# Local attention: the scores of four parts on four 32-row strips at once, with six probability buffers

**Profiler page.** One profiled execution on the slowest core, in us unless ns is written; L12 is line 12 of the kernel. 1 busy time (PEld: TensorE's weight loads), 2 busy tenths in 40 slices (PEclk: granted clock), 3 DMA queues, 4 the chain that ended last, 5 costly groups with the idle time before them and its releaser, 6 DMA issues. The chain is left out here.

```text
span 1381.6 us, 18606 instructions
## 1 busy us (share of the span) xinstructions
PE 947.0 (69%) x5933; PEld 729.4 (53%) x5933; DVE 764.1 (55%) x2045; ACT 502.0 (36%) x1205; POOL 438.0 (32%) x579
## 2 busy tenths in 40 slices
PE   3179999983884899988649473663905429995266
PEld 3147777773563577676527352442403329994144
DVE  6823323225336577665444757886887603335886
ACT  2144555431341566767314232331831002113232
POOL 3312222221652323222136302443030767002443
PEclk8679999995896999999769787795955559996697
DMA  2099700001111000000111100000005563500000
GB/s 69 2 304 138 96 1 1 1 0 35 47 39 31 1 1 1 1 1 1 31 41 49 47 1 1 1 1 0 1 1 141 134 159 82 164 24 0 0 9 23
DMA packets 102831, 58.03 MB, mean 42 GB/s; under 512 B 30225, under 2 KB 95889, under 8 KB 102609
## 3 DMA queue, kind: packets, MB, share of 16 engines
q1 hardware_dynamic: 99792, 50.81, 16.5%
q0 software_dynamic: 2944, 6.04, 1.7%
HBM read 35.89 MB, written 20.94 MB: 41 GB/s over the span
## 5 line engine op out<-in xcount | busy, mean ns | idle before, releaser
L823 POOL TENSOR_SCALAR_AFFINE_SELECT cha_pr<-cha_pr 128x256 f32<-128x256 f32 x128 | 52.8, 413 | 171.6 <-ACT cha_pr L971 171.6
L1213 POOL TENSOR_TENSOR at_qkT<-at_part 128x512 f32<-128x512 f32 x48 | 61.0, 1271 | 143.7 <-DVE at_part L1280 143.7
L1017 DVE RECIPROCAL cha_rden<-cha_ps_o 128x4 f32<-128x4 f32 x64 | 11.7, 183 | 157.6 <-PE cha_ps_o L888 157.6
L1308 DVE TENSOR_REDUCE at_negm<-at_ps_s 128x1 f32<-128x256 f32 (+1 forms) x144 | 45.8, 360 | 79.7 <-PE at_ps_s L1159 74.3
L1238 ACT ACTIVATE at_pr<-at_ps_s,at_negm 128x256 f32<-128x256 f32 (+1 forms) x144 | 60.3, 425 | 77.9 <-DVE at_negm L1308 58.2
L971 ACT ACTIVATE cha_pr<-cha_ps_s 128x384 f32<-128x384 f32 x128 | 62.2, 487 | 48.4 <-PE cha_ps_s L870 48.4
L1155 PE MATMUL at_ps_s<-at_qkT 128*128 128x256 f32 (+1 forms) x288 | 67.7, 345 | 0.0
L886 PE MATMUL cha_ps_o<-cha_V,cha_pr 128*128 128x128 f32 x256 | 63.5, 330 | 2.2 <-POOL cha_pr L823 2.2
L427 POOL DMA_INDIRECT moe_xs<-x_rows,m_source x46 | 44.5, 966 | 60.9 <-POOLq L69 47.5
L1182 PE MATMUL at_ps_o<-at_V,at_prT 128*128 128x128 f32 x448 | 61.7, 275 | 0.0
L518 ACT ACTIVATE moe_h<-moe_hb 128x512 f32<-128x512 f32 x46 | 29.0, 630 | 82.0 <-DVE moe_hb L549 81.9
(11 more groups left out here) (427 smaller groups left out, 2754.2 us busy)
## 6 DMA issues: line engine op xcount, KB each, us to landing
inverse_planes<-all_zeros SPq DMA_DIRECT2D x1, 8256.0 KB, 64.9
dlr_inverse<-inverse_planes SPq DMA_DIRECT2D x32, 256.0 KB, 4.3
dlr_spread<-decay_rows SPq DMA_DIRECT2D x16, 256.0 KB, 3.9
lt_planes<-all_xnT SPq DMA_DIRECT2D x16, 256.0 KB, 2.5
dlr_lower<-lt_planes SPq DMA_DIRECT2D x16, 256.0 KB, 3.3
early_W<-in_L_ffn_W SPq DMA_DIRECT2D x1, 2048.0 KB, 11.0
early_b<-in_L_ffn_b SPq DMA_DIRECT2D x1, 2048.0 KB, 15.5
x_rows<-all_xn SPq DMA_DIRECT2D x8, 256.0 KB, 2.3
```

Of the source, the lines that this page charges most:

```text
L823: nc.gpsimd.affine_select(out=diag, in_=diag, compare_op=ALU.is_ge, fill=0.0, base=0, pattern=[[0, 2], [1, P]], channel_multiplier=-1).the ...
L1213: nc.gpsimd.tensor_tensor(qkT[:, b % NBUF, 2 * c:2 * c + u, :].rearrange("p u t -> p (u t)"), part[:, i % 2, 0, 0:u * T], part[:, i % 2, 1 ...
L1308: ins = nc.vector.tensor_reduce(negm[:, k, j:j + 1], ps_s[:, i % 2, span(j)], AX, ALU.max, negate=True)
```

**Old kernel.**

| what | before |
|---|---|
| median of 3 runs | 1386.08 us (1385.86 to 1389.03) |
| the profiled execution | 1383.53 us, its span 1381.6 us |
| TensorE (PE) busy over the span | 947.0 us (69%) |
| VectorE (DVE), ScalarE (ACT), GpSimd (POOL) busy | 764.1, 502.0, 438.0 us |
| first and last mask of the local attention | 84.3 and 296.5 us |

**Reference program.**

```python
Q = _normalize((x @ W_q.T).reshape(b, t, N_HEADS, D_HEAD))      # N_HEADS = 16, D_HEAD = 4
K = _normalize((x @ W_k.T).reshape(b, t, N_HEADS, D_HEAD))
V = (x @ W_v.T).reshape(b, t, N_HEADS, D_VALUE)                 # D_VALUE = 64
Qn = _normalize(jnp.einsum('bthd,hde->bthe', Q, W_nudge))
scores = jnp.einsum('bqhd,bkhd->bhqk', Qn, K) * SCALE
...
scores = scores + k_bonus.transpose(0, 2, 1)[:, :, None, :]
causal = jnp.triu(jnp.ones((t, t), dtype=bool), k=1)
scores = jnp.where(causal[None, None], -jnp.inf, scores)
attn = jax.nn.softmax(scores, axis=-1)
out = jnp.einsum('bhqk,bkhv->bqhv', attn, V).reshape(b, t, N_HEADS * D_VALUE)
return out @ W_out.T
```

**Patch.** The scores of four heads are issued together, one head on each 32-row strip and into its own PSUM bank: first the four matmuls of 256 columns, then the four of 128. They wait until the exponentials of all earlier heads are done. The ring of probabilities has six tiles instead of three, and the values matmuls come three heads after, instead of two. The score banks grow from three to four, and the turning tile shrinks from two banks to one, so each turn waits until ScalarE has copied the turn before it.

```diff
--- before.py
+++ after.py
@@ -764,7 +764,8 @@
     K_LOW, K_MID, K_HIGH = slice(0, 1), slice(1, 6, 4), slice(2, 5)
     with ExitStack() as ctx:
         s = Scope(nc, ctx, "cha")
-        SR = 3
+        SR = 6
+        VALUES_LAG = 3
         wide = a.wide
         wideT = s.sb("wideT", [P, 2, 2, HG, T], BF16)
         rest = s.sb("rest", [P, TB, 2 * H_ * DH])
@@ -776,10 +777,10 @@
         rden = s.sb("rden", [P, 2, TB, 2])
         o = s.sb("o", [P, 2, TB, H_ * DV])
         oT = s.sb("oT", [P, 8, T])
-        ps_s = s.ps("ps_s", [P, SR, 512])
+        ps_s = s.ps("ps_s", [P, GR, 512])
         o_banks = s.ps("ps_o", [P, 2, 512])
         ps_o = [o_banks[:, k, :].rearrange("p (j h v) -> p j h v", j=TB, h=2) for k in range(2)]
-        ps_t = s.ps("ps_t", [P, 2, 512])
+        ps_t = s.ps("ps_t", [P, 512])
         ps_v = s.ps("ps_v", [P, 512])
         PAIRS = H_ // 2
         (widened, w_turned, w_stored, v_ready, v_stored, scored, expd, masked, summed, o_ready,
@@ -835,13 +836,13 @@
                 qk, j = divmod(u, TB)
                 i = NW * b + u
 
-                if i >= 2:
-                    pe.wait_ge(w_stored, i - 1)
-                if b >= 3 and u < 2:
-                    pe.wait_ge(o_stored, NO * (b - 3) + u + 3)
+                if i:
+                    pe.wait_ge(w_stored, i)
+                if b >= 3 and u == 0:
+                    pe.wait_ge(o_stored, NO * (b - 2))
                 for t in range(HG):
 
-                    ins = nc.tensor.matmul(ps_t[:, i % 2, t * P:(t + 1) * P],
+                    ins = nc.tensor.matmul(ps_t[:, t * P:(t + 1) * P],
                                            lhsT=wide[:, b % 2, qk, j, t * GR:(t + 1) * GR, :].rearrange("p h c -> p (h c)"),
                                            rhs=g.ident_b[:], start=True, stop=True)
                 ins.then_inc(w_turned, 1)
@@ -858,16 +859,19 @@
                 nc.tensor.matmul(ps_v[:], lhsT=g.xnT[:, n * P:(n + 1) * P], rhs=g.Wv[:, c * 512:(c + 1) * 512],
                                  start=True, stop=True).then_inc(v_ready, 1)
 
-            def scores(b, h):
-                i = b * H_ + h
-                if h == 0:
+            def scores(b, t):
+                i = b * H_ + t * GR
+                if t == 0:
                     pe.wait_ge(w_stored, NW * (b + 1))
-                if i >= SR:
-                    pe.wait_ge(expd, i - SR + 1)
-                t, r = h // GR, slice(h % GR * 32, h % GR * 32 + 32)
-                kT, qT = wideT[r, b % 2, 1, t, :], wideT[r, b % 2, 0, t, :]
-                nc.tensor.matmul(ps_s[:, i % SR, 0:T], lhsT=kT[:, 0:P], rhs=qT[:, 0:T], start=True, stop=True)
-                nc.tensor.matmul(ps_s[:, i % SR, T:T + P], lhsT=kT[:, P:T], rhs=qT[:, P:T], start=True, stop=True).then_inc(scored, 1)
+                if i:
+                    pe.wait_ge(expd, i)
+                rows = [slice(r * 32, r * 32 + 32) for r in range(GR)]
+                for r in range(GR):
+                    kT, qT = wideT[rows[r], b % 2, 1, t, :], wideT[rows[r], b % 2, 0, t, :]
+                    nc.tensor.matmul(ps_s[:, r, 0:T], lhsT=kT[:, 0:P], rhs=qT[:, 0:T], start=True, stop=True)
+                for r in range(GR):
+                    kT, qT = wideT[rows[r], b % 2, 1, t, :], wideT[rows[r], b % 2, 0, t, :]
+                    nc.tensor.matmul(ps_s[:, r, T:T + P], lhsT=kT[:, P:T], rhs=qT[:, P:T], start=True, stop=True).then_inc(scored, 1)
 
             def values(b, h):
                 i = b * H_ + h
@@ -894,12 +898,12 @@
                 if u == 0:
                     pe.wait_ge(o_ready, PAIRS * (b + 1))
 
-                if i >= 2:
-                    pe.wait_ge(o_stored, i - 1)
-                if b + 2 < B and u < 2:
-                    pe.wait_ge(w_stored, NW * (b + 2) + u + 3)
+                if i:
+                    pe.wait_ge(o_stored, i)
+                if u == 0:
+                    pe.wait_ge(w_stored, NW * min(b + 3, B))
                 for q in range(4):
-                    ins = nc.tensor.transpose(ps_t[:, i % 2, q * P:(q + 1) * P],
+                    ins = nc.tensor.transpose(ps_t[:, q * P:(q + 1) * P],
                                               o[:, b % 2, j, (4 * c + q) * P:(4 * c + q + 1) * P], g.ident[:])
                 ins.then_inc(o_turned, 1)
 
@@ -919,10 +923,11 @@
                 make_values(0, u)
             for i in range((B + 1) * H_):
                 b, h = divmod(i, H_)
-                if b < B:
-                    scores(b, h)
-                if 2 <= i < B * H_ + 2:
-                    values((i - 2) // H_, (i - 2) % H_)
+                if b < B and h % GR == 0:
+                    scores(b, h // GR)
+                v = i - VALUES_LAG
+                if 0 <= v < B * H_:
+                    values(v // H_, v % H_)
                 if b + 1 < B and h in TURN_IN:
                     turn_in(b + 1, h - TURN_IN[0])
                 if b + 1 < B and h in VALUES:
@@ -939,7 +944,7 @@
                 qk, j = divmod(u, TB)
                 if b >= 2 and u == 0:
                     act.wait_ge(scored, H_ * (b - 1))
-                nc.scalar.activation(wideT[:, b % 2, qk, :, j * P:(j + 1) * P], ps_t[:, u % 2, :].rearrange("p (t c) -> p t c", t=HG),
+                nc.scalar.activation(wideT[:, b % 2, qk, :, j * P:(j + 1) * P], ps_t[:].rearrange("p (t c) -> p t c", t=HG),
                                      ACT.Copy).then_inc(w_stored, 1)
 
             def keep_values(b, u):
@@ -956,7 +961,7 @@
                 if b and u == 0:
                     act.wait_ge(proj, TB * b)
                 nc.scalar.activation(oT[:, 4 * c:4 * c + 4, j * P:(j + 1) * P],
-                                     ps_t[:, u % 2, :].rearrange("p (q c) -> p q c", q=4), ACT.Copy).then_inc(o_stored, 1)
+                                     ps_t[:].rearrange("p (q c) -> p q c", q=4), ACT.Copy).then_inc(o_stored, 1)
 
             for u in range(NW):
                 keep_turned(0, u)
@@ -965,10 +970,10 @@
             for i in range((B + 1) * H_):
                 b, h = divmod(i, H_)
                 if b < B:
-                    act.wait_ge(scored, i + 1)
+                    act.wait_ge(scored, GR * (i // GR + 1))
                     if i >= SR:
                         act.wait_ge(summed, i - SR + 1)
-                    nc.scalar.activation(pr[:, i % SR, :], ps_s[:, i % SR, 0:T + P], ACT.Exp).then_inc(expd, 1)
+                    nc.scalar.activation(pr[:, i % SR, :], ps_s[:, i % GR, 0:T + P], ACT.Exp).then_inc(expd, 1)
                 if b + 1 < B and h in TURN_IN:
                     keep_turned(b + 1, h - TURN_IN[0])
                 if b + 1 < B and h in VALUES:
```

**Outcome.** Run time went down by 1.0%.

The changed kernel takes 1371.70 us (median of 4 runs, 1370.49 to 1374.43) against 1385.97 us (median of 4 runs, 1383.04 to 1389.03). The ratio is 0.990, 95% interval 0.9873 to 0.9926: 14.3 us faster. The profiled executions have spans of 1369.3 us and 1381.6 us, 12.3 us apart.

What follows compares the result with a forecast made beforehand. TensorE was taken to bound the local attention stage. Cheaper score groups save 35 us, the single turning bank gives back 13 us, net 22 us: 1364 us predicted, from 1351 to 1377.

Steps and rivals of the forecast that it cites:

- TensorE is the limit of the stage: Local attention stage: TensorE busy all 60 us between 200 and 260 us; time removed there shortens the kernel nearly one for one.
- A group of four would cost 0.70 us: Scores: estimate between 0.45 us (full overlap) and 0.93 us (serial), against 1.80 us; saves 1.10 us in 32 groups, 35 us.
- The single turning bank stalls eight turns of a sequence by 0.2 us: Turning tile: waiting for ScalarE's copy makes a 1.3 us cycle against 1.1 us of work; 13 us over eight sequences.
- Mask and normalisation stay covered too: Local attention stage: the mask and normalisation work would stay hidden behind other work, with no time given back.
- The wait for all four exponentials: Before each scores group: mostly covered by three lagging values steps and ScalarE's room; perhaps a tenth or two at group boundaries.
- The way to the other side: Serial strips save 29 us; uncovered copy and exponential cost 35 us, single bank 13 us; near 1405 us; chance of slower 0.08.

**Why the prediction was right in direction, and too high in the gain.**

The main cause: four scores matmuls on four 32-row strips take the time of one. With the rest of the change kept and only the grouping taken out, the kernel took 1398.1 us, against 1371.7 us with it: 26.4 us. The change as a whole brought 14.3 us, because its other parts (one turning bank, values three heads behind, six tiles) cost 11.7 us by themselves (1398.1 against 1386.4 us for the kernel before, run beside it).

The prediction was 1364 us (1351 to 1377), from 35 us saved and 13 us given back, 22 us in all. Measured were 1371.7 us. Its steps, with "a sequence" as the time from one first projection to that of the next sequence in the steady stretch:

- TensorE is the limit of the stage, and what is taken from it shortens the kernel: right. TensorE was busy for 60 of 60 us there before, and a sequence shrank from 27.76 to 24.83 us.
- A group of four would cost 0.70 us, between full overlap and one after another: mis-sized. The four 256-column matmuls took 0.29 us together, one took 0.28 us, and the values followed 0.27 us after either began. So a group costs 0.45 us, three of four parts cost nothing, and 12 x 0.45 = 5.4 us of each sequence is saved, 43 us in eight, not 35.
- The single turning bank stalls eight turns of a sequence by 0.2 us, 13 us in all: the mechanism was right, its size and half its place missed. The cycle from turn to turn was as forecast (1.28 and 1.35 us, against about 1.3), but only where no scores stood between two turns. The four turning-out steps took 5.36 us, where 6.27 - 1.35 = 4.92 us is work: 0.44 us a sequence. With two banks for these turns alone a sequence was 0.43 us shorter. The four turning-in steps took 4.48 us, where 5.42 - 1.35 = 4.07 us is work: 0.41 us. Together that is 0.85 us a sequence instead of 1.6 us. In the turning-in steps, though, the bank is not all: with two banks used in turn everywhere they still took 4.34 us, and the scores group then waited longer.
- The rest of the bank's price lies where the prediction did not look, at the two ends of the stage, where no scores cover it. The kernel before with only one turning bank took 8.6 us more (ratio 1.0058, 1.0033 to 1.0084), with the steady sequence unchanged at 27.76 us. At the start the four turns ahead of the first scores stand apart (groups of 0.61 us with pauses of 0.69 us). TensorE stays at half clock, 1.2 GHz, through the values products that follow (2.07 us instead of 1.12 us for each of the last three), and the first scores come at about 85 us instead of 81.7 us. At the end the last four turns wait for each copy, and the projection behind them runs partly at half clock (2.92 us instead of 1.95 us): 3.6 us. The page "TensorE: Matmul & The Clock Gate" of the Trainium skill, Part 1, says that this clock follows how busy the engine has lately been; the trace agrees, at 2.07 and 1.12 us for the same product.
- "Mask and normalisation stay covered too": this step failed. The mask did. But the values one head later move VectorE's division and its split of the next inputs, and behind them its add of the first projection, whose bank the second projection needs: 1.02 us a sequence. With the lag of two put back alone, the kernel took 1361.0 us, a sequence was 1.04 us shorter, and the two projections were 3.12 us apart instead of 4.09 us.
- Not named at all: the bank of the values products was always single, and its copy was covered by the scores in between. Without them four such steps took 7.22 us, where 7.97 - 1.35 = 6.62 us is work: 0.60 us a sequence. With this bank and the turning bank used in turn they took 6.64 us. The Trainium skill, "TensorEngine Tiling (Array Packing)", section "PSUM Bottleneck", warns of this: tiling speeds up TensorE but not the emptying of PSUM. The trace agrees, in that three of the four things given back (0.44, 0.60 and a part of the 0.41 us) are ScalarE's copies out of a single bank.
- The wait for all four exponentials was left to the range: right. TensorE's weight loads for the scores waited 6.2 us for it in the whole stage, and 9.1 us when the other waits were gone.
- The way to the other side has a slip: serial strips would have saved 32 x (1.80 - 0.93) = 28 us, not 29, which moves its 1405 us by one. Neither of its conditions came about.

In a sequence, then, 5.40 us were saved and 0.44 + 0.41 + 0.60 + 1.02 = 2.47 us given back, which leaves the 2.93 us measured. Eight times that is 23.4 us. That this lies near the forecast 22 us is luck: 43 us were saved and 20 us given back, against 35 and 13 in the forecast, and over half of the 20 us came from two waits that it had at nothing. What brought the kernel from there to 14.3 us is outside the steady sequences. With the late start and the longer end the trace has the end of the stage 18.0 us earlier, and the rest, with no line changed, was 5.7 us longer in the one trace of it than in the one of before. With the single banks and half of the late add taken away together, the kernel took 1347.65 us, 38 us less than before: most of the 43 us was there to be had.

One thing stays open: whether the rest is longer because of the change. In eight traces of eight kernels with the same code behind the stage it took 1072.1 to 1079.0 us, without order: 1072.1 us in the slowest kernel of all, 1078.8 us in the kernel before with one turning bank, 1079.0 us in the fastest. It differs mainly in two stretches that each take one of about two times (166.0 to 166.4 or 169.3 to 169.5 us; 104.1 to 104.7 or 107.5 to 109.2 us), the latter at a clock of 0.98 in the trace of the kernel before and 0.94 in that of the changed kernel. Runs of one kernel lie as far apart: the kernel before took from 1380.75 to 1389.03 us. That fits chance in where the clock falls and rises, but one trace of a kernel does not show that it is chance.

**What to carry to other kernels.**

Price a removed piece of work also by what it covered: when the scores left three of four steps, ScalarE's copies out of two single-banked tiles and a late add came into the open, and gave back 2.5 of 5.4 us. Before a ring or a lag is lengthened, follow who else is moved by it: a lag of three delayed VectorE's program by a step and cost about 1 us a sequence, where with a lag of two the masks still came nearly in time. When PSUM is full, look for banks that are idle in other steps of the same loop rather than shrink a double buffer to one; two banks used in turn by four kinds of work, with the add moved forward, brought a sequence from 24.83 to 23.14 us, 1.7 of the 2.5 us.

**What the runs showed of the hardware.**

- Matmuls on four 32-row strips into four banks, issued one behind another, run at the same time without any loss that shows: 0.29 us for four against 0.28 us for one, bf16, 256 columns.
- Four short groups of matmuls with a pause of 0.69 us between any two were followed by four products at 1.2 GHz (2.02 to 2.08 us); the same groups in pairs, with one pause of 0.26 us, by one at 1.2 GHz and three at 2.4 GHz (1.12 to 1.13 us). One bank fewer cost 8.6 us in a kernel whose steady steps did not change at all.
- The same code behind the stage took 1072.1 to 1079.0 us from trace to trace, and 20 runs of the kernel before 1380.75 to 1389.03 us. A difference of 3 us between two kernels of this length is better read from the stretch that differs than from the whole.
